# Cross-attention's split context placed in the homes of the self-attention activations, with narrower value matmuls

## The chip, the cores and the metric

The kernel runs on one core of a Trainium2 chip. A core has a matmul engine (PE, whose loading of the stationary operand is shown apart as PEld), a vector engine (DVE), a scalar engine (ACT), a general engine (POOL) and an engine that issues transfers (SP). Each engine runs its own instructions in order and waits on semaphores for the others. The metric is the device time of one execution in microseconds (us), the median of several runs; lower is better.

## The reference, cut to what matters

Eight batches of 224 rows with 1024 features (1792 rows in all) pass through two layers.

```python
x = x + xattn(layernorm(x), ctx_2048, mask)     # ctx: (8, 750, 1024)
    # scores = h @ ctx.T / 32, masked, softmax, readout = attn @ ctx
x = x + ffn(layernorm(x), ...)
    # attn = causal self-attention(rmsnorm(x, ln1)), 16 heads of 64
    # mod  = 0.1 * tanh(attn @ A)               # A: (1024, 16)
    # h    = rmsnorm(x, ln2)
    # gate = silu(h @ W_in.T + mod * (h @ A) @ B)
    # out  = x + (gate * (h @ W_up.T)) @ W_down.T   # 4096 hidden
```

The attention output is used only through `attn @ A`, so the kernel folds `Wv`, `Wo` and `A` into 16 columns for each head: the values of a head are 16 numbers for each row instead of 64.

## The kernel before, in words

All products are kept near float32 accuracy: each operand is split in a high part (rounded to fp32r) and a low part (the rest), and a product is three matmuls, high x high, high x low, low x high (`PASSES`). ACT makes the high part (a copy), DVE the low part (a subtraction).

There are four stages, each a block that ends with a barrier of all engines.

1. `fold`. PE multiplies `A` with `Wo` and the result with `Wv`. SP issues the loads in one order written out by hand: `a`, `b`, four parts of `wo`, then (after a wait for POOL's low part of `b`, semaphore `b_split`) three stores of `b`'s parts into `b_stack`, then `ln1`, `ln2`, the mask, four parts of `wv`, two tiles of x, four chunks of the context. `b` lies in 32 partitions of 2048 numbers. PE waits for `wv` part by part (line 177).
2. `cross`. 16 tiles of 112 rows, two for each batch, in a software pipeline: in one step PE does the scores of tile t (line 424), the readout of tile t-1 (line 454) and the value projection of tile t-2 (line 463). For each batch the context is loaded twice, transposed (`ctT`, class `Context`) and in rows (`cx`), and split on ACT and DVE. The normalised result `zT` of a tile (line 504, 588) is stored to DRAM, and so are its values and the residual: DVE adds the readout to `xb` (line 619, called x1 below), ACT scales `xb` into a tile of its own, `resid` (line 508), and POOL stores that (line 389). SP loads `xb` for tile t (line 343, function `load_xb`) when tile t-2's `resid` and `z` have been computed. What SP issues in a batch stands in `batch`: x tiles, six context row blocks, `xb`, mask, eight transposed chunks, `xb`. After the last batch SP issues the two weight tiles of the first head pair. POOL scales them at the end of the stage (line 663).
3. `self_attention`. All 1792 columns of `zT` lie in SBUF as four blocks of 448, two in `z_first` and two in `z_last`; SP loads them at the stage's start, each in four pieces of two feature chunks (line 776, semaphores `zz_in`). Eight head pairs; a pair has 16 quarters (x = 0 to 15), four for each block: k projection in two quarters, q projection in two (12 matmuls each, line 801). Beside each quarter's projection PE does the scores of an earlier unit (one head of one batch; lines 815, 817), the transposes of a still earlier one's probabilities (line 825) and the value matmuls of the one before that (line 836). The transposed probabilities lie in `probT`, split by ACT (line 869) and DVE (line 926). The next pair's weights are loaded by SP (`load_w`, line 658), scaled by POOL, and split by ACT and DVE (lines 669, 673) in quarters 4 and 6, between their other work.

   The value matmul takes two key tiles of 112 and 224 query columns. For the second key tile the first 112 queries see nothing (causal), and `probT` has a slot of zeros for that, set once by POOL:
   ```python
   for n, (kt, b) in enumerate(((0, 0), (1, 0), (0, 1), (1, 1))):
       nc.tensor.matmul(ps_o[v.bi][0:2 * R, 0:S], vb[..., kt, v.head, :],
                        probT[:, v.u % 2, b, (1 - kt):(3 if kt == 0 else 4):(1 if kt == 0 else 3), :], ...)
   ```
4. `ffn`. 32 hidden tiles, twice (for each half of the rows): gate, up and down products (lines 1082, 1091, 1106).

SBUF homes follow the stages: `ctT`, `cx`, `xnT`, `zT` of cross-attention have homes of their own which end with that stage, and `z_first` and `z_last` begin after it.

Of the kernel before, what the change touches and what calls it, by code (L numbers as in the profile page):

```python
# [18 lines left out]
F32 = mybir.dt.float32  # L19
# [7 lines left out]
P = 128  # L27
# [54 lines left out]
def fold(nc, dram, keep, first):  # L82
# [3 lines left out]
    with ctx:  # L86
# [13 lines left out]
        b_raw = sb("b_raw", [NF, R * P])  # L100
        b_hi, b_lo = sb("b_hi", [NF, R * P], F32R), sb("b_lo", [NF, R * P], F32R)
# [14 lines left out]
        @block.sync  # L116
        def _(sp):
            sp.dma_start(a_sb[:], dram["a"].rearrange("(c p) r -> p c r", p=P)).then_inc(a_in, 16)
            sp.dma_start(b_raw[:], dram["b"]).then_inc(b_in, 16)
            for i in range(LOADS):  # L120
                sp.dma_start(wo[:, i * LC:(i + 1) * LC, :],
                             dram["wo"][i * LC * P:(i + 1) * LC * P, :].rearrange("(c p) n -> p c n", p=P)).then_inc(wo_in[i], 16)
            sp.wait_ge(b_split, 1)
            for i, part in enumerate((b_hi, b_lo, b_hi)):
                sp.dma_start(dram["b_stack"][:, i * R:(i + 1) * R].rearrange("f r n -> f (r n)"),
                             part[:].bitcast(F32)).then_inc(b_out, 16)
# [97 lines left out]
class Context:  # L224
# [4 lines left out]
    def __init__(self, nc, dram, sb, sem):  # L229
        self.nc, self.dram = nc, dram  # L230
        self.raw = sb("ctT_raw", [P, self.RING, M])
        self.parts = sb("ctT", [P, DC, 2, MP], F32R)
        self.loaded = [sem(f"ctT_in{i}") for i in range(self.RING)]
        self.hi, self.lo, self.used = sem("ctT_hi"), sem("ctT_lo"), sem("ctT_used")
# [20 lines left out]
def cross(nc, dram, keep, first, weights):  # L255

    ctx = ExitStack()
    with ctx:
# [8 lines left out]
        cx = sb("cx", [P, MC, 2, D], F32R)  # L267
        xb = sb("xb", [TS, 2, D])
        xn = sb("xn", [TS, D])
        xnT = sb("xnT", [P, 2, DC, TS], F32R)  # L270
# [3 lines left out]
        resid = sb("resid", [TS, D])  # L274
        zT = sb("zT", [P, 2, DC, TS], F32R)
# [52 lines left out]
        def _(sp):  # L328
# [38 lines left out]
            weights.load(sp, 0, ("wk", "wq"), 0, None)  # L367

        @block.gpsimd
        def _(pool):  # L370
# [6 lines left out]
            def step(at):  # L377
# [9 lines left out]
                if tm2 is not None:  # L387
                    wait(pool, resid_ready, tm2.count())
                    pool.dma_start(dram["resid"][bass.ds(tm2.index * TS, TS), :], resid[:]).then_inc(resid_out, 16)
# [82 lines left out]
        def _(act):  # L472
# [6 lines left out]
            def step(at):  # L479
# [20 lines left out]
                if tm2 is not None:  # L500
# [6 lines left out]
                    wait(act, resid_out, (tm2.count() - 1) * 16)  # L507
                    nc.scalar.activation(resid[:], xb[:, tm2.par, :], ACT.Identity, bias=res_bias[:],
# [167 lines left out]
def self_attention(nc, dram, keep, weights, zz):  # L676
# [3 lines left out]
    with ctx:  # L680
# [15 lines left out]
        probT = sb("probT", [TS, 2, 2, 4, TS], F32R)  # L696
# [9 lines left out]
        zz_in = [[sem(f"zz_in{i}_{c}") for c in range(DC // 2)] for i in range(NB)]  # L706
# [3 lines left out]
        pt_done, pt_hi, pt_lo, pv_done, o_added, zeroed, acc_zero = (sem(n) for n in ("pt_done", "pt_hi", "pt_lo", "pv_done", "o_added", "zeroed", "acc_zero"))  # L710
# [51 lines left out]
        def _(sp):  # L762
# [24 lines left out]
        def _(pe):  # L787
            def quarter(pair, ppar, x, at):
# [40 lines left out]
                if v is not None:  # L829
# [20 lines left out]
        def _(act):  # L850
# [3 lines left out]
            def quarter(pair, ppar, x, at):  # L854
# [10 lines left out]
                if t is not None:  # L865
                    wait(act, pt_done, t.count)
                    wait(act, zeroed, 2)
                    wait(act, pv_done, t.count - 2)
                    nc.scalar.activation(probT[:, t.u % 2, 0, 1:4, :].rearrange("p b t -> p (b t)"),
# [17 lines left out]
        def _(pool):  # L887
# [3 lines left out]
            nc.gpsimd.memset(probT[:, 0, :, 0, :].bitcast(F32), 0.0).then_inc(zeroed, 1)  # L891
            nc.gpsimd.memset(probT[:, 1, :, 0, :].bitcast(F32), 0.0).then_inc(zeroed, 1)
# [6 lines left out]
        def _(dve):  # L899
# [3 lines left out]
            def quarter(pair, ppar, x, at):  # L903
# [20 lines left out]
                if t is not None:  # L924
                    wait(dve, pt_hi, t.count)
                    nc.vector.tensor_tensor(probT[:, t.u % 2, 1, 1:4, :].rearrange("p b t -> p (b t)"),
                                            ps_t[t.u % 2][0:TS, 0:3 * TS],
                                            probT[:, t.u % 2, 0, 1:4, :].rearrange("p b t -> p (b t)").bitcast(F32),
# [257 lines left out]
def program(nc, dram):  # L1186
    ctx = ExitStack()
    with ctx:
# [17 lines left out]
        weights = Weights(nc, dram, keep, sb, sem)  # L1206
        with ExitStack() as inner:
# [8 lines left out]
            first = Context(nc, dram, isb, lambda n: inner.enter_context(nc.semaphore(n)))  # L1216
            fold(nc, dram, keep, first)
            cross(nc, dram, keep, first, weights)
        weights.parts = sb("w", [P, 2, 2, 2, DC, P], F32R)
        z_first = sb("z_first", [P, NT // 2, 2, DC, TS], F32R)  # L1220
        with nc.sbuf_tensor("z_last", [P, NT // 2, 2, DC, TS], F32R) as z_last:
            self_attention(nc, dram, keep, weights, (z_first, z_last))
# [34 lines left out]
```

## Time and profile before

| | |
|---|---|
| median of 3 runs | 2843.68 us (2841.36 to 2848.64) |
| the profiled execution | 2845.53 us, span of its instructions 2843.9 us |
| PE busy | 2756.5 us, 97% of the span, 14104 matmuls |
| DVE, ACT, POOL busy | 48%, 30%, 12% |
| fold | 0 to 39.2 us |
| cross-attention | 39.2 to 444.9 us |
| self-attention | 444.9 to 945.6 us |
| FFN | 945.6 to 2843.9 us |

A busy share says how long an engine had an instruction in hand. Matmuls overlap (the next streams in while the last drains), so the printed duration of one is longer than its share of the time: what counts is the distance from the end of one to the end of the next. PE's clock has two levels, 1.2 and 2.4 GHz; the profile shows what was granted as a share of the higher one.

### The profile page before, as it was taken

What the parts mean: (1) busy time and instruction counts of PE and PEld (TensorE: products, weight loads), DVE (VectorE), ACT (ScalarE), POOL (GpSimd) and SP (SyncE); (2) the same over time, 40 slices, a digit from 0 to 9 for tenths busy, and PEclk for the clock granted to TensorE, in tenths of its full rate; (3) what the DMA queues carried; (4) which work ended last, traced back from release to release, by engine and by line L of the source; (5) the groups of instructions that cost most, each with busy time, mean ns of one, the idle gap of its engine ahead of it and who ended that gap; (6) DMA issues with size and microseconds to landing.
All of it is one profiled execution on the core that took longest, in us unless ns stands there. A gap on an engine that the chain in (4) does not pass through costs nothing.

```text
span 2843.9 us, 39643 instructions
## 1 busy us (share of the span) xinstructions
PE 2756.5 (97%) x14104; PEld 2454.2 (86%) x14104; DVE 1359.4 (48%) x2644; ACT 857.6 (30%) x1615; POOL 327.1 (12%) x221
## 2 busy tenths in 40 slices
PE   6999997999999999999999999999999999999999
PEld 3888886998989888888888888888888888888887
DVE  4877764777767433433333333333333333333333
ACT  3555543665656311111111111112111112111120
POOL 0001011100000111111111111102111111111110
PEclk8999998999999999999999999999999999999999
DMA  7777758000100311112111111152111111111111
GB/s 248 254 239 238 238 187 266 32 23 24 44 24 1 133 61 48 46 59 65 55 45 54 53 65 53 45 239 74 67 53 45 59 53 60 53 45 60 53 60 59
DMA packets 86921, 254.40 MB, mean 89 GB/s; under 512 B 9728, under 2 KB 30128, under 8 KB 86432
## 3 DMA queue, kind: packets, MB, share of 16 engines
q1 hardware_dynamic: 81184, 227.38, 24.5%
q0 software_dynamic: 5632, 25.69, 2.5%
q8 instruction: 57, 0.93, 0.1%
q14 instruction: 48, 0.39, 0.0%
HBM read 219.22 MB, written 33.82 MB: 89 GB/s over the span
## 4 chain that ended last, share of the span: by engine, by line
PE 66%; issue 0%; DVE 0%
PE ps_g L1082 22%; PE ps_u L1091 22%; PE ps_d L1106 21%; PE ps_g L1070 1%; PE ps_d L1062 0%; DVE out_acc L1171 0%
## 5 line engine op out<-in xcount | busy, mean ns | idle before, releaser
L1082 PE MATMUL ps_g<-z_first,w 128*128 128x448 f32 x3072 | 647.1, 366 | 1.5 <-PEq L680 1.5
L1091 PE MATMUL ps_u<-z_first,w 128*128 128x448 f32 x3072 | 646.1, 365 | 0.0
L1082 PEld LDWEIGHTS ps_g<-z_first,w 128*128 128x128 f32 x3072 | 578.1, 188 | 51.3 <-issue 1.6
L1106 PE MATMUL ps_d<-wd,hid 128*128 128x512 f32 x2688 | 615.9, 390 | 4.1 <-issue 4.1
L1091 PEld LDWEIGHTS ps_u<-z_first,w 128*128 128x128 f32 x3072 | 576.5, 188 | 48.9
L1106 PEld LDWEIGHTS ps_d<-wd,hid 128*128 128x128 f32 x2688 | 504.4, 188 | 109.2 <-issue 4.7
L663 POOL TENSOR_TENSOR w_raw<-w_raw,ln 128x1024 f32<-128x1024 f32 x146 | 277.5, 1904 | 1950.1 <-DMA w_raw<-in_w_in 1623.4
L1158 DVE TENSOR_TENSOR prod<-gate,ps_u 128x448 f32<-128x448 f32 x128 | 79.5, 621 | 853.5 <-PE ps_u L1091 852.6
L1171 DVE TENSOR_TENSOR out_acc<-ps_d,out_acc 128x512 f32<-128x512 f32 x448 | 309.6, 691 | 269.6 <-PE ps_d L1106 269.6
L1128 ACT ACTIVATE gate<-ps_g 128x448 f32<-128x448 f32 x128 | 69.7, 544 | 931.9 <-PE ps_g L1070 931.9
L1133 ACT ACTIVATE hid<-prod 128x448 fp32r<-128x448 f32 x128 | 74.0, 578 | 572.2 <-DVE prod L1158 572.2
L673 DVE TENSOR_TENSOR w<-w_raw,w 128x1024 fp32r<-128x1024 f32 x146 | 175.8, 1239 | 39.0 <-ACT w L669 38.9
L669 ACT ACTIVATE w<-w_raw 128x1024 fp32r<-128x1024 f32 x146 | 146.7, 1045 | 43.9 <-POOL w_raw L663 38.7
L424 PE MATMUL ps_s<-ctT,xnT 128*112 128x376 f32 x768 | 141.7, 341 | 5.5 <-DVE low L582 3.1
L454 PE MATMUL ps_r<-cx,pT 128*112 128x512 f32 (+1 forms) x576 | 144.6, 411 | 1.9 <-DVE pT L568 1.9
L424 PEld LDWEIGHTS ps_s<-ctT,xnT 128*112 128x112 f32 x768 | 132.9, 179 | 6.9 <-issue 5.8
L454 PEld LDWEIGHTS ps_r<-cx,pT 128*112 128x112 f32 (+1 forms) x576 | 104.4, 184 | 35.5 <-DVE pT L568 2.1
L876 ACT ACTIVATE prob<-prob,low 112x112 f32<-112x112 f32 (+1 forms) x256 | 109.1, 427 | 77.3 <-DVE low L919 77.1
L801 PE MATMUL ps_k<-z_first,w 128*128 128x448 f32 x384 | 90.4, 384 | 20.6 <-DMA z_first<-zT_dram 13.3
L1162 DVE TENSOR_TENSOR hid<-prod,hid 128x448 fp32r<-128x448 f32 x128 | 80.4, 628 | 41.3 <-ACT hid L1133 41.3
L801 PEld LDWEIGHTS ps_k<-z_first,w 128*128 128x128 f32 x384 | 73.0, 198 | 29.4 <-issue 19.5
L1150 DVE TENSOR_TENSOR wd<-wd_raw,wd 128x1024 fp32r<-128x1024 f32 x65 | 93.2, 1434 | 3.9 <-ACT wd L1121 3.9
(135 smaller groups left out, 2476.7 us busy)
## 6 DMA issues: line engine op xcount, KB each, us to landing
w_raw<-in_w_in SPq DMA_DIRECT2D x65, 512.0 KB, 3.3
w_raw<-in_w_up SPq DMA_DIRECT2D x65, 512.0 KB, 4.4
wd_raw<-in_w_down SPq DMA_DIRECT2D x65, 512.0 KB, 3.3
ctT_raw<-in_ctxT SPq DMA_DIRECT2D x64, 375.0 KB, 6.9
ctx_raw<-in_ctx SPq DMA_DIRECT2D x40, 512.0 KB, 7.9
zT_dram<-zT POOLq DMA_DIRECT2D x16, 896.0 KB, 5.3
xa<-in_x SPq DMA_DIRECT2D x16, 448.0 KB, 8.3
xb<-in_x SPq DMA_DIRECT2D x16, 448.0 KB, 7.3
```

The lines of the kernel that those rows point to most:

```text
L424: last = nc.tensor.matmul(ps_s[0:TS, m, 0:MH], xnT[:, u, c, :], ctT[:, c, v, m * MH:(m + 1) * MH], start=(c == 0 and i == 0), stop=(c == D ...
L454: last = nc.tensor.matmul(ps_r[0:TS, h, :], pT[rows_of(m), u, m, :], cx[rows_of(m), m, v, h * 512:(h + 1) * 512], start=(m == 0 and i == 0 ...
L663: self.nc.gpsimd.tensor_tensor(self.raw[:, i], self.raw[:, i], self.keep[norm][:].unsqueeze(2).to_broadcast([P, DC, P]), ALU.mult).then_in ...
L669: self.nc.scalar.activation(self.parts[:, slot, i, 0], self.raw[:, i], ACT.Copy).then_inc(self.hi, 1)
L673: self.nc.vector.tensor_sub(self.parts[:, slot, i, 1], self.raw[:, i], self.parts[:, slot, i, 0].bitcast(F32)).then_inc(self.lo, 1)
L801: last = nc.tensor.matmul(ps_p[i][:, 0:BW], w[:, ppar, i, a, c, :], zz[blk // 2][:, blk % 2 * BT:(blk % 2 + 1) * BT, b, c, :], start=(c == ...
L876: nc.scalar.activation(prob[:, s.u, keys_of(qt)], prob[:, s.u, keys_of(qt)], ACT.Exp, bias=low[:, s.u, qt:qt + 1], scale=-1.0, accum_out=t ...
L1082: nc.tensor.matmul(ps_g[b][:, 0:BW], gu[:, k % 2, 0, u, c, :], z(v, c), start=(c == 0 and i == 0), stop=False)
L1091: last = nc.tensor.matmul(ps_u[b][:, 0:BW], gu[:, k % 2, 1, u, c, :], z(v, c), start=(c == 0 and i == 0), stop=(c == DC - 1 and i == 2))
L1106: last = nc.tensor.matmul(ps_d[(k // 2 * ADDS + at) % 4][:], hid[:, k + g, u, j * P:(j + 1) * P], wd[:, k + g, v, h * 512:(h + 1) * 512], ...
L1150: nc.vector.tensor_sub(wd[:, k, 1], wd_raw[:], wd[:, k, 0].bitcast(F32)).then_inc(wd_lo, 1)
L1171: nc.vector.tensor_tensor(part, ps_d[(k // 2 * ADDS + at) % 4][:], part, ALU.add).then_inc(added, 1)
```

## The change

- `z_first` and `z_last` are allocated before cross-attention. `ctT` and `xnT` become views into `z_first`; `cx` and `zT` views into `z_last`.
- `resid` goes: ACT scales `xb` in place (after a wait for `z`, which reads the same tile), POOL stores `xb`, and SP loads the next `xb` into that home after the store of tile t-2 has landed (`resid_out`).
- At the end of cross-attention's SP program, after the last tile's scores are done, SP loads blocks 0 and 1 of `zT` into `z_first`. The self-attention stage loads only blocks 2 and 3; the values of the first pair and the weights of the second are issued after block 2 instead of after block 1.
- `probT` has three slots instead of four. The second key tile's value matmuls write 112 columns instead of 224; the order of the four becomes (0,0), (1,0), (1,1), (0,1). The zero slots, their two memsets and ACT's wait for them go.
- In `fold`, `b` lies in 128 partitions of 512 numbers instead of 32 of 2048.

```diff
-        b_raw = sb("b_raw", [NF, R * P])
+        BQ = R * P * NF // P
+        b_raw = sb("b_raw", [P, BQ])
...
-            sp.dma_start(b_raw[:], dram["b"]).then_inc(b_in, 16)
+            sp.dma_start(b_raw[:], dram["b"].rearrange("f (q n) -> (f q) n", n=BQ)).then_inc(b_in, 16)
...
-        self.parts = sb("ctT", [P, DC, 2, MP], F32R)
+        self.parts = home[:, 0:DC * 2 * MP].rearrange("p (c o m) -> p c o m", c=DC, o=2)
...
-        cx = sb("cx", [P, MC, 2, D], F32R)
+        cx = keep["z_last"][:].rearrange("p t o c n -> p (t o c n)")[:, 0:MC * 2 * D].rearrange("p (m o d) -> p m o d", m=MC, o=2)
...
-        xnT = sb("xnT", [P, 2, DC, TS], F32R)
+        xnT = tail(keep["zz"][0], DC * 2 * MP)
...
-        resid = sb("resid", [TS, D])
-        zT = sb("zT", [P, 2, DC, TS], F32R)
+        zT = tail(keep["z_last"], MC * 2 * D)
...
             def load_xb(t):
-                wait(sp, resid_ready, t.count() - 2)
-                wait_alone(sp, z_ready, t.count() - 2, passed["sp"])
+                wait_alone(sp, resid_out, (t.count() - 2) * 16, passed["sp"])
...
             weights.load(sp, 0, ("wk", "wq"), 0, None)
+            sp.wait_ge(ctT_used, NT * DC)
+            for i in range(2):
+                sp.wait_ge(zT_out, 16 * BT * (i + 1))
+                for c in range(0, DC, 2):
+                    sp.dma_start(keep["zz"][0][:, i * BT:(i + 1) * BT, :, c:c + 2].bitcast(F32),
+                                 dram["zT"][:, i * BT:(i + 1) * BT, :, c:c + 2]).then_inc(keep["zz_in"][i][c // 2], 16)
...
-                    wait(act, resid_out, (tm2.count() - 1) * 16)
-                    nc.scalar.activation(resid[:], xb[:, tm2.par, :], ACT.Identity, bias=res_bias[:],
+                    wait(act, z_ready, tm2.count())
+                    nc.scalar.activation(xb[:, tm2.par, :], xb[:, tm2.par, :], ACT.Identity, bias=res_bias[:],
                                          scale=res_scale[:]).then_inc(resid_ready, 1)
...
-        probT = sb("probT", [TS, 2, 2, 4, TS], F32R)
+        probT = sb("probT", [TS, 2, 2, 3, TS], F32R)
...
-            for i in range(NB):
+            for i in range(2, NB):
+                for c in range(0, DC, 2):
+                    sp.dma_start(zz[1][:, (i - 2) * BT:(i - 1) * BT, :, c:c + 2].bitcast(F32),
+                                 dram["zT"][:, i * BT:(i + 1) * BT, :, c:c + 2]).then_inc(zz_in[i][c // 2], 16)
                 if i == 2:
                     load_v(0, 0)
                     load_w(1)
-                for c in range(0, DC, 2):
-                    sp.dma_start(zz[i // 2][:, i % 2 * BT:(i % 2 + 1) * BT, :, c:c + 2].bitcast(F32),
-                                 dram["zT"][:, i * BT:(i + 1) * BT, :, c:c + 2]).then_inc(zz_in[i][c // 2], 16)
...
-                    for n, (kt, b) in enumerate(((0, 0), (1, 0), (0, 1), (1, 1))):
-                        last = nc.tensor.matmul(ps_o[v.bi][0:2 * R, 0:S],
+                    for n, (kt, b) in enumerate(((0, 0), (1, 0), (1, 1), (0, 1))):
+                        last = nc.tensor.matmul(ps_o[v.bi][0:2 * R, kt * TS:S],
                                                 vb[:, vpar, v.blk * BT + v.bi * 2 + kt, v.head, :],
-                                                probT[:, v.u % 2, b, (1 - kt):(3 if kt == 0 else 4):(1 if kt == 0 else 3), :],
+                                                probT[:, v.u % 2, b, 2 * kt:kt + 2, :],
```

## Rows read from the trace of the kernel before

**Rows 1.** Busy time by stretch: PE, PEld, DVE, ACT, POOL, PEclk, DMA share, GB/s.
```profile
444.90:484.00 39.10, 28.26 (x126) 23.68 (x127) 14.81 (x33) 14.70 (x30) 5.98 (x6) 0.81 1.06 323
945.60:2843.90 1898.30, 1890.39 (x8976) 1684.55 (x8976) 702.37 (x902) 330.95 (x455) 245.29 (x130) 1.00 0.19 66
```

**Rows 2.** Timeline of fold: start us, us, engine line, idle before with its releaser.
```profile
6.95 4.49 POOL L152 TENSOR_TENSOR b_lo<-b_raw,b_hi 32x2048 fp32r<-32x2048 f32 x1 [4.43 <-ACT b_hi L193]
...
29.30 1.92 PE L177 MATMUL ps_wvT<-wv,woa 128*32 128x512 f32 x8 [0.64 <-DMA wv<-in_wv]
...
32.12 1.92 PE L177 MATMUL ps_wvT<-wv,woa 128*32 128x512 f32 x8 [0.90 <-DMA wv<-in_wv]
```

**Rows 3.** Busy time by stretch, the four microseconds in fold with low DMA share.
```profile
16.00:20.00 4.00, 4.00 (x11) 0.87 (x9) 0.00 (x0) 1.70 (x8) 0.00 (x0) 1.00 0.71 163
```

**Rows 4.** DMA issues of the page: KB each, median us from issue to landing.
```profile
xb<-in_x SPq DMA_DIRECT2D x16, 448.0 KB, 7.3
...
resid_dram<-resid POOLq DMA_DIRECT2D x16, 448.0 KB, 3.4
```

**Rows 5.** Timeline of cross-attention: one step of its loop, and its tail.
```profile
240.01 0.53 POOL L389 DMA_DIRECT2D resid_dram<-resid  x1 [5.45 <-ACT resid L508]
...
247.08 0.33 SPq L343 DMA_DIRECT2D xb<-in_x  x1
...
400.83 0.53 POOL L389 DMA_DIRECT2D resid_dram<-resid  x1 [7.05 <-ACT resid L508]
...
425.48 1.28 DVE L619 SCALAR_TENSOR_TENSOR xb<-ps_r,gain,xb 112x1024 f32<-112x1024 f32 x1 [6.71 <-PE ps_r L454]
```

**Rows 6.** Timeline of the first 40 us of self-attention.
```profile
444.97 15.55 SPq L776 DMA_DIRECT2D z_first<-zT_dram  x8
...
446.09 2.36 DVE L673 TENSOR_TENSOR w<-w_raw,w 128x1024 fp32r<-128x1024 f32 x2 [5.71 <-ACT w L669]
...
450.01 2.58 PE L801 MATMUL ps_k<-z_first,w 128*128 128x448 f32 x6 [10.66 <-DMA z_first<-zT_dram]
...
458.33 1.49 PE L801 MATMUL ps_k<-z_first,w 128*128 128x448 f32 x6 [1.47 <-DMA z_first<-zT_dram]
...
463.90 0.43 SPq L658 DMA_DIRECT2D w_raw<-in_wk  x1
...
469.57 1.49 PE L801 MATMUL ps_k<-z_first,w 128*128 128x448 f32 x6 [0.80 <-DMA z_first<-zT_dram]
...
472.48 1.89 POOL L663 TENSOR_TENSOR w_raw<-w_raw,ln 128x1024 f32<-128x1024 f32 x1 [25.20 <-DMA w_raw<-in_wk]
...
479.74 0.43 PE L815 MATMUL ps_s<-k_high,q_stack 128*112 128x112 f32 x1 [2.68 <-DVE low L919]
...
482.84 4.02 PE L801 MATMUL ps_k<-z_last,w 128*128 128x448 f32 x12
```

**Rows 7.** Groups of instructions, line 836: count, busy us, mean ns, idle before.
```profile
L836 PE MATMUL ps_o<-probT,vb 112*32 112x224 f32 x512 | 82.4, 283 | 4.6 <-DVE probT L926 4.4
...
L836 PEld LDWEIGHTS ps_o<-probT,vb 112*32 112x32 f32 x512 | 51.1, 110 | 9.1 <-DVE probT L926 8.4
```

**Rows 8.** Timeline of PE over one steady quarter of self-attention.
```profile
515.96 0.45 PE L825 MATMUL ps_pt<-ident,prob 112*112 112x112 f32 x3
516.18 0.64 PE L836 MATMUL ps_o<-probT,vb 112*32 112x224 f32 x4
516.66 2.62 PE L801 MATMUL ps_k<-z_first,w 128*128 128x448 f32 x12
519.12 0.21 PE L815 MATMUL ps_s<-k_high,q_stack 128*112 128x112 f32 x1
```

**Rows 9.** Timeline of ACT, DVE and PE after that k projection.
```profile
519.32 2.23 ACT L863 ACTIVATE k_high<-ps_k 64x448 fp32r<-64x448 f32 x4 [1.59 <-PE ps_k L801]
...
522.76 0.50 DVE L926 TENSOR_TENSOR probT<-ps_pt,probT 112x336 fp32r<-112x336 f32 x1
...
523.32 0.64 PE L836 MATMUL ps_o<-probT,vb 112*32 112x224 f32 x4
```

More of the change, by code:

```diff
@@ L99, in fold @@
         v_cols, a_cols = keep["v_cols"], keep["a_cols"]
-        b_raw = sb("b_raw", [NF, R * P])
-        b_hi, b_lo = sb("b_hi", [NF, R * P], F32R), sb("b_lo", [NF, R * P], F32R)
+        BQ = R * P * NF // P
+        b_raw = sb("b_raw", [P, BQ])
+        b_hi, b_lo = sb("b_hi", [P, BQ], F32R), sb("b_lo", [P, BQ], F32R)
         mask8 = sb("mask8", [TS, B, M], U8)
@@ L124, in _ @@
             for i, part in enumerate((b_hi, b_lo, b_hi)):
-                sp.dma_start(dram["b_stack"][:, i * R:(i + 1) * R].rearrange("f r n -> f (r n)"),
+                sp.dma_start(dram["b_stack"][:, i * R:(i + 1) * R].rearrange("f r n -> f (r n)").rearrange("f (q n) -> f q n", n=BQ),
                              part[:].bitcast(F32)).then_inc(b_out, 16)
@@ L227, with __init__ @@
     RING = 4
-    def __init__(self, nc, dram, sb, sem):
+    def __init__(self, nc, dram, sb, sem, home):
         self.nc, self.dram = nc, dram
         self.raw = sb("ctT_raw", [P, self.RING, M])
-        self.parts = sb("ctT", [P, DC, 2, MP], F32R)
+        self.parts = home[:, 0:DC * 2 * MP].rearrange("p (c o m) -> p c o m", c=DC, o=2)
         self.loaded = [sem(f"ctT_in{i}") for i in range(self.RING)]
@@ L266, in cross @@
         ctx_raw = sb("ctx_raw", [P, CXR, D])
-        cx = sb("cx", [P, MC, 2, D], F32R)
+        cx = keep["z_last"][:].rearrange("p t o c n -> p (t o c n)")[:, 0:MC * 2 * D].rearrange("p (m o d) -> p m o d", m=MC, o=2)
         xb = sb("xb", [TS, 2, D])
         xn = sb("xn", [TS, D])
-        xnT = sb("xnT", [P, 2, DC, TS], F32R)
+        flat = lambda z: z[:].rearrange("p t o c n -> p (t o c n)")
+        tail = lambda z, n: flat(z)[:, n:n + 2 * DC * TS].rearrange("p (o c n) -> p o c n", o=2, c=DC)
+        xnT = tail(keep["zz"][0], DC * 2 * MP)
         prob = sb("prob", [TS, 2, MPP])
@@ L388, in step @@
                     wait(pool, resid_ready, tm2.count())
-                    pool.dma_start(dram["resid"][bass.ds(tm2.index * TS, TS), :], resid[:]).then_inc(resid_out, 16)
+                    pool.dma_start(dram["resid"][bass.ds(tm2.index * TS, TS), :], xb[:, tm2.par, :]).then_inc(resid_out, 16)
                     wait(pool, zT_lo, tm2.count())
@@ L705, in self_attention @@
         ps_o = [pb("ps_o0", [P, 512]), pb("ps_o1", [P, 512])]
-        zz_in = [[sem(f"zz_in{i}_{c}") for c in range(DC // 2)] for i in range(NB)]
+        zz_in = keep["zz_in"]
         vb_in = [sem("vb_in0"), sem("vb_in1")]
@@ L709, in self_attention @@
         s_done, low_ready, exp_done, rinv_ready, prob_ready = (sem(n) for n in ("s_done", "low_ready2", "exp_done2", "rinv_ready2", "prob_ready"))
-        pt_done, pt_hi, pt_lo, pv_done, o_added, zeroed, acc_zero = (sem(n) for n in ("pt_done", "pt_hi", "pt_lo", "pv_done", "o_added", "zeroed", "acc_zero"))
+        pt_done, pt_hi, pt_lo, pv_done, o_added, acc_zero = (sem(n) for n in ("pt_done", "pt_hi", "pt_lo", "pv_done", "o_added", "acc_zero"))
         k_zero = sem("k_zero")
@@ L866, in quarter @@
                     wait(act, pt_done, t.count)
-                    wait(act, zeroed, 2)
                     wait(act, pv_done, t.count - 2)
-                    nc.scalar.activation(probT[:, t.u % 2, 0, 1:4, :].rearrange("p b t -> p (b t)"),
+                    nc.scalar.activation(probT[:, t.u % 2, 0].rearrange("p b t -> p (b t)"),
                                          ps_t[t.u % 2][0:TS, 0:3 * TS], ACT.Copy).then_inc(pt_hi, 1)
@@ L890, in _ @@
             pool.wait_ge(k_zero, 2)
-            nc.gpsimd.memset(probT[:, 0, :, 0, :].bitcast(F32), 0.0).then_inc(zeroed, 1)
-            nc.gpsimd.memset(probT[:, 1, :, 0, :].bitcast(F32), 0.0).then_inc(zeroed, 1)
             with pool.Fori(1, HP) as pair:
@@ L925, in quarter @@
                     wait(dve, pt_hi, t.count)
-                    nc.vector.tensor_tensor(probT[:, t.u % 2, 1, 1:4, :].rearrange("p b t -> p (b t)"),
+                    nc.vector.tensor_tensor(probT[:, t.u % 2, 1].rearrange("p b t -> p (b t)"),
                                             ps_t[t.u % 2][0:TS, 0:3 * TS],
-                                            probT[:, t.u % 2, 0, 1:4, :].rearrange("p b t -> p (b t)").bitcast(F32),
+                                            probT[:, t.u % 2, 0].rearrange("p b t -> p (b t)").bitcast(F32),
                                             ALU.subtract).then_inc(pt_lo, 1)
@@ L1206, in program @@
         weights = Weights(nc, dram, keep, sb, sem)
+        z_first = sb("z_first", [P, NT // 2, 2, DC, TS], F32R)
+        keep["zz_in"] = [[sem(f"zz_in{i}_{c}") for c in range(DC // 2)] for i in range(NB)]
         with ExitStack() as inner:
@@ L1215, in program @@
             keep["xa_in"] = [inner.enter_context(nc.semaphore(f"xa_in{i}")) for i in range(2)]
-            first = Context(nc, dram, isb, lambda n: inner.enter_context(nc.semaphore(n)))
+            first = Context(nc, dram, isb, lambda n: inner.enter_context(nc.semaphore(n)),
+                            z_first[:].rearrange("p t o c n -> p (t o c n)"))
             fold(nc, dram, keep, first)
+            late = ExitStack()
+            z_last = late.enter_context(nc.sbuf_tensor("z_last", [P, NT // 2, 2, DC, TS], F32R, side="right"))
+            keep["zz"], keep["z_last"] = (z_first, z_last), z_last
+            keep["sb"] = isb
             cross(nc, dram, keep, first, weights)
         weights.parts = sb("w", [P, 2, 2, 2, DC, P], F32R)
-        z_first = sb("z_first", [P, NT // 2, 2, DC, TS], F32R)
-        with nc.sbuf_tensor("z_last", [P, NT // 2, 2, DC, TS], F32R) as z_last:
+        with late:
             self_attention(nc, dram, keep, weights, (z_first, z_last))
```

## Prediction

> **What bounds the kernel now.** The page comes first: PE is busy for 97% of the span, in every stage, so time can come only from stretches in which PE waits, runs at its lower clock, or does work that it need not do. The busy time by stretch says where those are. In the FFN PE is busy for 1890.4 of 1898.3 us at a granted clock of 1.00 [rows 1]; the change touches nothing there, and two thirds of the time stay. At the start of self-attention PE is busy for 28.3 of 39.1 us at 0.81 [rows 1]: this is the worst stretch. The timeline then tells why it waits there and in fold [rows 2, 6], and one quarter of the steady loop, read from end to end, tells what a value matmul costs [rows 8].
>
> **The change part by part.**
>
> *Fold.* SP holds everything behind `b_split`, which POOL sets at 6.95 + 4.49 = 11.44 us [rows 2]. With 512 numbers a partition instead of 2048, POOL's step is a quarter, 4.49 / 4 = 1.1 us, so SP goes on at least 3.4 us earlier (ACT's copy before it shrinks too; I don't count it). What that buys is seen at PE: two waits for `wv`, 0.64 and 0.90 us, 1.54 together [rows 2]. More can't be had, since PE's chain before the first `wv` matmul does not move. Transfers bound the loads: between 16 and 20 us the transfer engines are 0.71 busy [rows 3], 0.29 x 4 = 1.2 us lost while SP issues late; that hole is what closes. So between 1.2 and 1.54: I take **1.4 us**. If the 128 pieces of `b` are slower than 32, `b_split` still has those 3.4 us in hand: 0 at worst.
>
> *Cross-attention.* The views change addresses, not shapes, and ACT's new wait for `z` is on work that DVE does before the scale that ACT waits for already: nothing. The new wait is SP's, for the residual store of tile t-2. In the loop the store is issued at 240.01 and lands 3.4 us later, at 243.4; SP reaches that tile's load at 247.08 [rows 4, 5]. Not yet a wait, by 3.7 us. Behind it on SP stand the mask, an x tile and eight context chunks, and behind those ACT's and DVE's splits. In the tail there is a real one: the store goes out at 400.83, so the last `xb` load can't leave before 404.2 and lands 7.3 us later, at 411.5; x1 of that tile starts at 425.48 and waited for PE [rows 4, 5]. 14 us cover it. The eight loads of `zT` follow, from about 405. Eight of them took SP 15.55 us to issue [rows 6], so they are out by 421, and the last lands some 10 us later at most, before the barrier at 444.97. Their cost is what they do to the tail's own stores; those are 448 to 896 KB against 14 us of cover. I take 0, with -0.5 and +2 as ends.
>
> *Start of self-attention.* PE begins at 450.01 after a wait for the first `zT` load; the weights have been split since 446.09 + 2.36 / 2 = 447.3 [rows 6]. With blocks 0 and 1 in place, PE starts at 447.3. The 24 k matmuls of block 0 ended at 458.33 + 1.49 = 459.82, 9.8 us after the start, of which 1.47 is a wait for a load, and a piece like it before the 12 matmuls between is some 0.3 [rows 6]; the other 8.0 stay, since they hold PE's lower clock just after idling (the first 6 took 2.58, the last 6 1.49). So k ends at 455.3: **4.5 us**. The load wait of block 1, **0.8** [rows 6], goes too.
>
> Then comes the larger piece. PE runs until 479.74 - 2.68 = 477.06, waits for DVE, and begins its next projection only at 482.84 [rows 6]. In steady state two quarters lie between the value matmuls at 516.18 and those at 523.32 [rows 8, 9], 3.57 us each; without the projection (519.28 - 516.82 = 2.46) the rest of a quarter takes 1.1 us. So 482.84 - 477.06 - 1.1 = **4.7 us** are lost. After the wait the clock is down: the 12 matmuls at 482.84 take 4.02 us where 12 take 2.62 at full clock [rows 6, 8], **1.4** more. What comes last here is the second pair's weights: issued at 463.90, scaled by POOL from 472.48 [rows 6], with ACT's and DVE's split of them ahead of the softmax in their order. After the change SP issues four loads (half of 15.55, 7.8 us) and one value load (463.90 - 460.52, 3.4) before these weights: at 444.97 + 11.2 = 456.2, 7.7 us earlier, while PE comes only 5.3 earlier. The wait shrinks by 2.4 us, about all of the 2.68 that PE saw; with it the clock holds. I leave 0.7 for what remains. Sum 4.5 + 0.8 + 4.7 + 1.4 - 0.7 = **10.7 us**. If the weights come no earlier, only 5.3 of it come; 12 at best.
>
> *Value matmuls.* 128 units with four each. Transposes end at 515.96 + 0.45 = 516.41, the four value matmuls at 516.18 + 0.64 = 516.82: 0.103 us each for 224 columns [rows 8]. Two of four now have 112. From one side, half the columns is half the time, 0.052; a 112-column score matmul ends 0.05 us after the projection (519.33 after 519.28), which says the same [rows 8]. From the other side, the weight load of one value matmul is shown with 0.110 [rows 7], longer than 0.103: if that paced, nothing would come. The score has the same width and larger weights, so it is the nearer row: 0.057, or 0.046 x 256 = 11.8 us in all. Not all of it arrives. In every fourth unit PE's value matmul follows directly on DVE: k projection ends at 519.28, ACT's high parts, DVE's low parts and `probT` end at 523.26, PE goes at 523.32 [rows 9]. That chain doesn't shorten, so of one of four gains about half is lost: 32 x 0.046 = 1.5. PE's waits for `probT`, 4.4 us now [rows 7], grow by about 1, and the last units, with no projection beside them, gain nothing, 0.4. So 11.8 - 2.9 = **8.9 us**. The ends are 0 and 11.8. Removing two memsets and ACT's wait for them is off the path: 0.
>
> The Trainium skill (TensorE: Matmul & The Clock Gate, "Back-to-back issue gap") speaks against the narrow matmul: in a stream of weight load and matmul pairs it gives about 81 ns for 128 columns, where the columns alone would be 53. By that the saving is an estimated (103 - 81) x 256 = 5.6 us and not 11.8. The score's 0.05 [rows 8] is against it, though that one follows a wide matmul; no row here has narrow matmuls in a row on 32 stationary columns.
>
> *Sum.* 1.4 + 0 + 10.7 + 8.9 = 21.0 us. Made against the profiled execution: 2845.53 - 21.0 = 2824.5, its span 2843.9 - 21.0 = 2822.9. The median of the runs lies 1.85 us under the profiled execution, so the median after is 2843.68 - 21.0 = **2822.7 us**.
>
> **Rivals.**
>
> *A: the value matmuls' weight loads set the pace, or DVE and ACT do.* For it: the 110 ns of a load [rows 7], and the chain above, at its limit once in four. Against: projections load 128 columns each and run 0.205 apart, and the score takes 0.05 [rows 8]. Then 0 to 3 of the 8.9 come: 2843.68 - 12.1 - 1.5 = 2830.1.
>
> *A2: a narrow pair of load and matmul has a floor between.* Halfway from 0.052 to 0.103 is 0.078: 0.025 x 256 = 6.4, less about 2.4 as above, 4.0: 2843.68 - 12.1 - 4.0 = 2827.6. The score speaks against it, but there one narrow matmul stands behind a wide one. (The rule of the skill cited above would be this case.)
>
> *B: the stall at 477 moves instead of going.* ACT meets the pair's weights a few us earlier as well, and the blocks' order puts more transfers ahead of the values. Then PE starts early and waits longer, the clock drops as before: 5.3 instead of 10.7, 2828.1.
>
> *C, the other side: SP's wait for the residual's store becomes the loop's bound.* A store that lands over 3.7 us later than now holds the mask, x and eight context chunks behind it, and these feed ACT and DVE in each of 14 steps. To cancel the gain it must cost 21 / 14 = 1.5 us a step, thus land over 5 us late and find no further cover. At 2 us a step: 2843.7 - 21 + 28 = 2850.7. Against it: the median landing is 3.4 us, and the load's data are used 14 us later [rows 4, 5].
>
> *D: the change doesn't do what it says.* If `z_first` loads in the tail hold up the last stores by 5 us for each of three tiles and the narrow matmuls give 1, then 2843.7 - 21 + 15 + 7.9 = 2845.6. Against it: 14 us of cover in the tail [rows 5].
>
> **How the numbers follow.** Forecast 0.68, A 0.07, A2 0.08, B 0.10, C 0.03, D 0.04. The forecast's own terms reach from -1.5 - 0.5 - 12 - 11.8, which is 2818, to about 2828; PE's clock after an idle stretch may return some us earlier or later, 2 us to either side. The range that leaves out under 2 in 10 reaches over A, A2 and B: 2815 to 2831. A measurement tells 0.3% (8.5 us) from no change: faster than 2835.2 are the forecast, A, A2 and B, 0.93; C is slower, 0.03; the rest is the same, 0.04.
>
> **What would show it.** The waits of PE for `wv` in fold gone and cross-attention beginning about 1.4 us earlier; cross-attention as long as before within 1 us; no wait of PE for `z_first`, the first k matmul some 2.4 us after the barrier; no wait of some us about 30 us into the stage and no lower clock there; value matmuls about 0.32 us for four and a quarter of 3.48 us instead of 3.57. The prediction is wrong if the tail is longer, if PE still waits for DVE before the second pair, or if the quarter stays above 3.54.

## The result, and the profile after

The changed kernel takes 2819.16 us (median of 4 runs, 2814.57 to 2820.57) where the kernel before took 2842.52 us beside it (4 runs, 2840.48 to 2848.64): ratio 0.9911, 95% interval 0.9892 to 0.9931. All ratios below are to the kernel before, timed beside the kernel named. The difference of the medians is 23.4 us; 21.0 were forecast, and 2819.16 lies inside the range. The profiled execution after took 2820.57 us, with a span of 2818.9.

First the busy time by stretch of the changed kernel: the hole in fold's transfers, the same 39.1 us of self-attention's start, and the FFN. Columns as in [rows 1].

```profile
16.00:20.00 4.00, 4.00 (x11) 0.94 (x10) 0.00 (x0) 0.77 (x4) 0.00 (x0) 1.00 1.06 294
...
438.50:477.60 39.10, 36.20 (x195) 33.00 (x196) 23.13 (x65) 21.52 (x50) 9.18 (x6) 0.90 0.88 266
...
918.70:2818.00 1899.30, 1892.30 (x8976) 1685.97 (x8976) 701.65 (x902) 330.77 (x455) 244.49 (x130) 1.00 0.19 66
```

In fold the transfer engines are busy without a hole (1.06 for 0.71 [rows 3]). At the start of self-attention PE is busy for 36.2 us instead of 28.3, at 0.90 instead of 0.81 [rows 1]. The FFN is what it was.

The timeline of the changed kernel, from the loads in cross-attention's tail to the first projection on block 2, against [rows 6]:

```profile
399.72 22.83 SPq L373 DMA_DIRECT2D z_first<-zT_dram  x8
...
438.50 5.42 SPq L780 DMA_DIRECT2D z_last<-zT_dram  x4
...
440.90 7.50 PE L808 MATMUL ps_k<-z_first,w 128*128 128x448 f32 x24 [8.04 <-DVE w L680]
...
446.34 0.44 SPq L665 DMA_DIRECT2D w_raw<-in_wk  x1
...
455.12 3.75 POOL L670 TENSOR_TENSOR w_raw<-w_raw,ln 128x1024 f32<-128x1024 f32 x2 [14.88 <-DMA w_raw<-in_wk]
...
465.41 2.61 PE L808 MATMUL ps_k<-z_last,w 128*128 128x448 f32 x12
```

PE starts 2.4 us after the barrier (438.50 to 440.90) where it needed 5.0; what it waits for is now the split of the weights, and all 24 k matmuls come in one piece. Block 2's first twelve follow at 465.41, in 2.61 us and with no wait ahead; that is 26.9 us after the barrier. Before, they came 37.9 us after it, behind a wait of 2.68 for DVE, and took 4.02.

One steady quarter on PE, against [rows 8], and the value matmuls' groups, against [rows 7]:

```profile
507.39 0.45 PE L832 MATMUL ps_pt<-ident,prob 112*112 112x112 f32 x3
507.61 0.54 PE L843 MATMUL ps_o<-probT,vb 112*32 112x224 f32 x4
507.99 2.60 PE L808 MATMUL ps_k<-z_first,w 128*128 128x448 f32 x12
...
511.43 2.62 PE L808 MATMUL ps_k<-z_first,w 128*128 128x448 f32 x12
```

```profile
L843 PE MATMUL ps_o<-probT,vb 112*32 112x224 f32 (+1 forms) x512 | 69.2, 258 | 4.2 <-DVE probT L930 3.8
...
L843 PEld LDWEIGHTS ps_o<-probT,vb 112*32 112x32 f32 x512 | 44.4, 110 | 10.8 <-DVE probT L930 8.6
```

Transposes end at 507.84, value matmuls at 508.15: four in 0.31 us, where before it was 0.41 [rows 8]. The weight load still shows 110 ns although the four now end 0.08 us apart in the mean, so its printed duration was never what paced them. Busy time fell from 82.4 to 69.2 us, 13.2 us.

### The profile page after: what moved, and what is told of

Its sections match the earlier page's. It is cut to its first block, busy times and chain, and to the rows that moved or that the text cites. A ratio compares the mean times of both kernels' runs of the same rounds, so it can differ in the third digit from the quotient of the medians.

```text
span 2818.9 us, 39633 instructions
## 1 busy us (share of the span) xinstructions
PE 2743.4 (97%) x14104; PEld 2442.5 (87%) x14104; DVE 1354.7 (48%) x2644; ACT 854.0 (30%) x1615; POOL 322.5 (11%) x219
## 4 chain that ended last, share of the span: by engine, by line
PE 67%; issue 0%; DVE 0%
PE ps_g L1086 22%; PE ps_u L1095 22%; PE ps_d L1110 22%; PE ps_g L1074 1%; PE ps_d L1066 0%; DVE out_acc L1175 0%
## 5 line engine op out<-in xcount | busy, mean ns | idle before, releaser
L431 PE MATMUL ps_s<-z_first 128*112 128x376 f32 x768 | 142.6, 343 | 5.8 <-DVE low L589 3.1
L461 PE MATMUL ps_r<-z_last,pT 128*112 128x512 f32 (+1 forms) x576 | 141.1, 404 | 0.6 <-DVE pT L575 0.6
L431 PEld LDWEIGHTS ps_s<-z_first 128*112 128x112 f32 x768 | 133.9, 180 | 7.1 <-issue 5.8
L461 PEld LDWEIGHTS ps_r<-z_last,pT 128*112 128x112 f32 (+1 forms) x576 | 102.2, 180 | 33.1 <-DVE pT L575 0.8
```

Source lines behind the costliest of these rows:

```text
L431: last = nc.tensor.matmul(ps_s[0:TS, m, 0:MH], xnT[:, u, c, :], ctT[:, c, v, m * MH:(m + 1) * MH], start=(c == 0 and i == 0), stop=(c == D ...
L461: last = nc.tensor.matmul(ps_r[0:TS, h, :], pT[rows_of(m), u, m, :], cx[rows_of(m), m, v, h * 512:(h + 1) * 512], start=(m == 0 and i == 0 ...
```

## Where the time went, by stage

Worked out from the starts of PE's instructions in each profiled run, in us. Fold: span start to the first score matmul, with PE's first matmul set at 7.55. Cross: first score matmul to last value projection. Start: from there to block 2's first projection. Rest: from there to the FFN's first matmul. FFN: from there to PE's last matmul. Medians of the runs in the last column; three kernels ran once.

| kernel | fold | cross | start | rest | FFN | median us |
|---|---|---|---|---|---|---|
| before | 47.7 | 391.4 | 43.8 | 462.8 | 1894.1 | 2842.52 |
| after | 46.1 | 386.4 | 32.9 | 453.4 | 1896.0 | 2819.16 |
| after_again | 46.1 | 387.3 | 32.9 | 449.4 | 1896.3 | 2818.48 |
| fold_only | 46.4 | 391.8 | 44.4 | 458.9 | 1895.9 | one run |
| narrow_only | 46.7 | 390.4 | 44.1 | 449.9 | 1893.9 | 2830.97 |
| wide_values | 46.7 | 386.7 | 33.0 | 460.7 | 1895.7 | 2828.55 |
| late_loads | 46.9 | 382.1 | 44.3 | 450.3 | 1893.6 | 2829.30 |
| in_place | 46.9 | 387.0 | 43.9 | 461.0 | 1893.6 | one run |
| weights_last | 46.2 | 392.8 | 44.7 | 450.8 | 1896.4 | one run |
| unrolled | 46.2 | 391.3 | 32.9 | 436.2 | 1896.0 | 2808.29 |
| unrolled_mate | 46.0 | 387.5 | 32.8 | 434.8 | 1893.5 | 2805.86 |
| std_first | 45.9 | 390.1 | 32.8 | 448.2 | 1893.6 | 2820.09 |
| unrolled_std | 46.4 | 393.0 | 32.5 | 434.7 | 1893.4 | 2806.43 |

Read it by column. "Start" knows two values, 44 and 33. "Rest" has three levels: 459 to 463 with wide value matmuls, 448 to 453 with narrow ones, 435 to 436 with narrow ones and the loop written out. "Cross" has no such levels.

## The experiments

**One part at a time.** Four kernels separate the change's parts.

*narrow_only*: the kernel before with the three-slot probT.

```
-  for n, (kt, b) in enumerate(((0, 0), (1, 0), (0, 1), (1, 1))):
-      nc.tensor.matmul(ps_o[v.bi][0:2 * R, 0:S], ..., probT[:, v.u % 2, b, (1 - kt):(3 if kt == 0 else 4):(1 if kt == 0 else 3), :], ...
+  for n, (kt, b) in enumerate(((0, 0), (1, 0), (1, 1), (0, 1))):
+      nc.tensor.matmul(ps_o[v.bi][0:2 * R, kt * TS:S], ..., probT[:, v.u % 2, b, 2 * kt:kt + 2, :], ...
```

> The kernel before with one edit: the three-slot probT, so that the second key tile's two value matmuls write 112 columns each. The loads and the fold are those of before. The forecast's term: four value matmuls in 0.32 us instead of 0.37, a steady quarter of 3.48 instead of 3.57, about 9 us less than before (0.3%). Rival A (weight loads or the chains of ACT and DVE set the quarter): 0 to 3 us less. Rival A2 (a floor under each pair of load and matmul): about 4 us less. The 29.6 us stall at the loop's first instructions and the wait for block 0's columns stay as they were.

2830.97 us against 2841.5, ratio 0.9960 (0.9946 to 0.9974): 10.5 us less. "Start" stays at 44.1. (The stall of 29.6 us that this expectation and that of late_loads name stands in no row: PE's wait there is 2.68 us in the kernel before [rows 6], in a quarter 8.5 us long.) Rivals A and A2 fall: 3 and 4 us lie outside the interval (7 to 15 us less).

*wide_values*: the changed kernel with those lines turned back.

> The changed kernel with the value matmuls as before (four slots in probT, all four 224 columns wide); the new split of the context and the loads in cross-attention's tail stay. My terms: the fold 1.4 us and self-attention's start 10.7 us less than before, so 12 us less, or 17 us if the 5 us by which the changed kernel's cross-attention was shorter belongs to the loads. If the value matmuls gave the whole gain, no more than 3 us less than before. The start of self-attention shows the same rows as in the changed kernel; quarters are back at 3.56 us.

2828.55 us, 0.9948 (0.9935 to 0.9962): 13.0 us less than before, near the 12 expected without the 5 us of cross-attention. "Start" is at 33.0, "rest" at 460.7. The two halves add up: 10.5 + 13.0 = 23.5 for the whole change's 23.4.

*late_loads*: the changed kernel without the loads in the tail.

```
-  sp.wait_ge(ctT_used, NT * DC)
-  for i in range(2): ... dma_start(keep["zz"][0][...], dram["zT"][...])
...
-  for i in range(2, NB):
+  for i in range(NB):
```

> The changed kernel with the loads in cross-attention's tail taken out: all four blocks load at the stage's start in the order of before. The narrow value matmuls and the new split stay. My terms: about 10.7 us more than the changed kernel, with the 29.6 us stall of the first loop instructions back. The rival for the 5 us that cross-attention lost against the forecast: if the tail loads did that, cross-attention is back at about 405.7 us and the sum is 15 us more; if it varies from run to run, cross-attention has any length between 400 and 406 us here.

2829.30 us, 0.9958 (0.9944 to 0.9972): 10.1 more than the changed kernel's 2819.16 (the two were not timed side by side), 10.7 expected. Its start is that of before but for some tenths (a wait of 3.5 for 2.68, twelve matmuls in 4.13 for 4.02); PE's waits and two rows of the timeline:

```profile
PE ps_k L802 <- DMA z_first<-zT_dram: 12.8, 4, 10.6
PE ps_s L816 <- DVE low L917: 3.5, 1, 3.5
```

```profile
439.92 2.58 PE L802 MATMUL ps_k<-z_first,w 128*128 128x448 f32 x6 [10.62 <-DMA z_first<-zT_dram]
...
473.34 4.13 PE L802 MATMUL ps_k<-z_last,w 128*128 128x448 f32 x12
```

Cross-attention took 382.1 us here, the shortest of all, without any load in its tail: the tail loads do not shorten it.

*fold_only*: b in 128 partitions for its split, on the kernel before.

```
-  b_raw = sb("b_raw", [NF, R * P])
+  BQ = R * P * NF // P
+  b_raw = sb("b_raw", [P, BQ])
... (b_hi, b_lo, the load and the stores likewise)
```

> The kernel before with b laid out in 128 partitions for its split, nothing else. Forecast: cross-attention starts 1.4 us earlier than in the kernel before (at about 37.8 us of the span instead of 39.25), with no wait of PE for the folded weights, and everything behind it is as before. If the fold's end also shortens cross-attention (the 5 us that I did not forecast), cross-attention takes about 401 us; if not, 404 to 406 us.

The first score matmul comes 1.3 us earlier than in the profile of before (46.4 for 47.7), and cross-attention is as long as before (391.8). But waits for `wv` remain, 0.25 and 0.99 us, which I had excluded. PE's timeline, first in fold_only, then in the changed kernel:

```profile
25.57 1.95 PE L178 MATMUL ps_wvT<-wv,woa 128*32 128x512 f32 x16 [0.72 <-ACT woa L206]
27.76 1.92 PE L178 MATMUL ps_wvT<-wv,woa 128*32 128x512 f32 x8 [0.25 <-DMA wv<-in_wv]
30.67 1.92 PE L178 MATMUL ps_wvT<-wv,woa 128*32 128x512 f32 x8 [0.99 <-DMA wv<-in_wv]
```

```profile
26.44 6.08 PE L178 MATMUL ps_wvT<-wv,woa 128*32 128x512 f32 x32 [0.72 <-ACT woa L206]
```

In fold_only the granted clock is 1.00 in all three stretches, and 16 matmuls with two parts of `wv` at hand take as long (1.95 us) as 8 with one part (1.92): of the 16, four start within 0.05 us and the next four some 0.4 us later; of the 8, two at a time do. In the changed kernel the waits are gone, but the 32 take 6.08 us instead of twice 1.95: the granted clock is 0.73 over that stretch, 0.50 from 27 to 29 us.

**The start: whose weights?** *weights_last* moves the second pair's values and weights behind block 3's loads.

```
   for i in range(2, NB):
       ... load block i ...
-      if i == 2:
+      if i == 3:
           load_v(0, 0)
           load_w(1)
```

> The changed kernel with one line moved: the second pair's values and weights are issued on SP after the loads of block 3 instead of between blocks 2 and 3. In the changed kernel they go out at 446.3 and the next loads take SP from 447.3 to 459.4, so they leave some 13 us later; their split had some 5 us in hand. If the second pair's weights are what PE waited for at the loop's first projections (my term of 4.7 us and the 1.4 of lower clock), that wait is back with about 8 us and a lower clock behind it, 8 to 10 us in all. If the loop's start itself or the blocks of zT set it, nothing changes there (0 to 1 us).

"Start" goes from 32.9 to 44.7, 11.9 us more, somewhat over what was expected. The barrier is at 445.01 here, so the weights go out 18.6 us after it (7.8 in the changed kernel) and POOL scales them 29.1 us after it (16.6). The 5 us in hand were less, since the softmax stands behind the weights' split and PE needs it before block 2. SP, POOL, ACT and DVE, then PE:

```profile
463.65 0.44 SPq L665 DMA_DIRECT2D w_raw<-in_wk  x1
...
474.08 3.74 POOL L670 TENSOR_TENSOR w_raw<-w_raw,ln 128x1024 f32<-128x1024 f32 x2 [27.33 <-DMA w_raw<-in_wk]
...
476.00 1.06 ACT L676 ACTIVATE w<-w_raw 128x1024 fp32r<-128x1024 f32 x1 [12.03 <-POOL w_raw L670]
...
477.09 1.82 DVE L680 TENSOR_TENSOR w<-w_raw,w 128x1024 fp32r<-128x1024 f32 x1 [12.36 <-ACT w L676]
```

```profile
480.89 0.43 PE L822 MATMUL ps_s<-k_high,q_stack 128*112 128x112 f32 x1 [9.78 <-DVE low L923]
...
483.81 3.99 PE L808 MATMUL ps_k<-z_last,w 128*128 128x448 f32 x12
```

The wait on PE names DVE's `low`, as before [rows 6], but the source is the load: ACT stood 12.03 us waiting for POOL's scaled weights and DVE 12.36 for ACT's part of their split, both ahead of the softmax in these engines' order, and POOL began 10.4 us after the load had been issued. The lower clock comes back with it (12 matmuls in 3.99 us). So the stall is the weights' place in SP's order, and neither the loop's first jump nor the blocks.

**Cross-attention's 5 us.** *in_place* puts the new residual and SP's new wait into the kernel before, with the places in SBUF untouched.

```
-  wait(sp, resid_ready, t.count() - 2)
-  wait_alone(sp, z_ready, t.count() - 2, passed["sp"])
+  wait_alone(sp, resid_out, (t.count() - 2) * 16, passed["sp"])
-  nc.scalar.activation(resid[:], xb[:, tm2.par, :], ...
+  nc.scalar.activation(xb[:, tm2.par, :], xb[:, tm2.par, :], ...
```

> The kernel before with one edit in cross-attention: the residual is written in place into xb, ACT waits for z instead of the last store, and SP's load of xb waits for the residual's store (the waits of the changed kernel), while every tile keeps its place of before. Cross-attention (first score matmul to last value matmul) took 391.4, 390.4 and 391.8 us in three kernels without the new homes and waits, and 386.4, 386.7 and 382.1 in three with them. If the waits are the cause, it takes 382 to 387 here; if the places in SBUF are, 390 to 392.

Cross-attention took 387.0 us in this one run. By itself that would have put the cause in the waits. *after_again* and the later kernels with the same cross-attention say otherwise:

> The changed kernel once more, unaltered, for what varies from one execution to the next and as the mate of the kernel without the loop. If cross-attention's length is a property of the kernel, it is again within 2 us of 386.4; if its waits and half-clock stretches fall differently each time, anything from 382 to 391. The two idle stretches of PE at the loop's turns (9.94 us each in the changed kernel's profile) come again.

2818.48 us, 0.9905 (0.9878 to 0.9932), cross-attention 387.3. By itself that would have counted for a property of the kernel; the later kernels decide. With the same code in this stage, cross-attention took 386.4, 387.3, 386.7, 392.8, 391.3 and 387.5 us (after, after_again, wide_values, weights_last, unrolled, unrolled_mate). The spread of 6.4 us covers the 5 us that I had set out to explain. The mean of the six is 388.7 and that of the three with neither waits nor places 391.2; whether 2.5 us of it belong to the change is open. The medians speak for less: beside narrow_only, late_loads has the new fold and the new cross-attention and is 1.7 us shorter, of which fold is about 0.8. Some 1 us is left, inside the noise.

*std_first* tests what makes the length vary: ACT takes the square root ahead of the last two chunks' split, DVE takes xn ahead of their low parts (ACT's part of the edit is shown).

```
-  first.split_high(act, t.batch + 1)
+  first.split_high(act, t.batch + 1, range(DC - 2))
   ...
   nc.scalar.activation(std[:], ve[:], ACT.Sqrt).then_inc(std_ready, 1)
+  if odd and t1 is not None:
+      first.split_high(act, t.batch + 1, range(DC - 2, DC))
```

> The changed kernel with another order on ACT and DVE in cross-attention's odd steps: ACT takes the square root for the norms before the split of context chunks 6 and 7 (not behind it), and DVE takes the reciprocal and xn of the next step ahead of the low parts of those two chunks and of z. Theory: cross-attention's length varies (382 to 393 us with the same code) because PE waits 1.6 to 2.5 us for xn in six to eight steps, behind chunks whose landing varies, and falls to half clock after some of them. Then these waits shrink by 1 to 1.6 us each, some of the half-clock stretches go, and cross-attention takes 378 to 384 us, 5 to 10 us less in the median. Rival: PE waits for the low parts of chunks 6 and 7 instead, and the length stays at 382 to 393 us or grows by up to 5.

2820.09 us, 0.9922 (0.9909 to 0.9936), cross-attention 390.1: no gain. The rival holds. PE's longest group of waits in cross-attention, of the changed kernel and then of std_first:

```profile
PE ps_t L443 <- DVE xn L565: 10.3, 7, 2.2
```

```profile
PE ps_s L431 <- DVE z_first L252: 13.0, 7, 2.8
```

The wait moved from xn to the context's low parts. The same place in the step, in after_again and in std_first, with ACT's and DVE's split of the last chunks there:

```profile
225.22 2.27 PE L431 MATMUL ps_s<-z_first 128*112 128x376 f32 x12
229.53 0.96 PE L443 MATMUL ps_t<-ident,xn 112*128 112x112 f32 x8 [2.04 <-DVE xn L565]
```

```profile
226.04 0.83 ACT L247 ACTIVATE z_first<-ctT_raw 128x750 fp32r<-128x750 f32 x1 [0.60 <-DMA ctT_raw<-in_ctxT]
...
228.87 1.78 DVE L252 TENSOR_TENSOR z_first<-ctT_raw,z_first 128x750 fp32r<-128x750 f32 x2
...
229.86 3.37 PE L431 MATMUL ps_s<-z_first 128*112 128x376 f32 x12 [2.84 <-DVE z_first L252]
233.03 1.49 PE L443 MATMUL ps_t<-ident,xn 112*128 112x112 f32 x8
```

In after_again the granted clock stays at 1.00 behind the wait, in std_first it is 0.64 during the twelve scores. The landing of the last chunk holds ACT for 0.60 us here; ACT has split it by 226.87, and DVE begins the low parts 2.0 us later, with xn (and `vout`, which waits for ACT) ahead in its order. So the order on DVE is part of the new wait. That no order of ACT and DVE would shorten the stage is not shown, and neither is what makes its length vary.

**A faster version.** The changed kernel's largest remaining wait in self-attention stood at the two turns of its loop over pairs. *unrolled* writes the loop out on PE, ACT and DVE.

```
-  with eng.Fori(2, HP - 1, 2) as pair:
+  for pair in range(2, HP, 2):
```

> The changed kernel with self-attention's loop over pairs written out on PE, ACT and DVE (SP's and POOL's loops stay), so that these engines never jump back. PE has two idle stretches of 9.94 us there, near 668 and 787 us, with 4.3 us of lower clock behind each. If the jump is the cause, both go: 2 x 14.2 = 28 us less at best, and some of it is lost where instructions must be brought in anyway; I expect 15 to 28 us less than the changed kernel. If the stretches come from the pair's loads or weights, they stay in place and the time is the same within 3 us.

2808.29 us, 0.9867 (0.9844 to 0.9890), beside after_again's 2818.48 on the same chip: 10 us less. The lower end of my 15 to 28 was not reached. The 9.94 us in my expectation was a misreading that no row bears out: PE's idle time is 4.0 us a turn, in two pieces. The changed kernel's turn near 668 us, its waits of that kind, and the same place of the pair in unrolled:

```profile
663.05 0.54 PE L843 MATMUL ps_o<-probT,vb 112*32 112x224 f32 x4
665.93 1.08 PE L808 MATMUL ps_k<-z_first,w 128*128 128x448 f32 x4 [2.34 <-issue]
668.66 3.35 PE L808 MATMUL ps_k<-z_first,w 128*128 128x448 f32 x8 [1.64 <-issue]
```

```profile
PE ps_k L808 <- issue: 8.0, 4, 2.3
```

```profile
663.49 2.61 PE L808 MATMUL ps_q<-z_last,w 128*128 128x448 f32 x12
666.95 2.60 PE L808 MATMUL ps_k<-z_first,w 128*128 128x448 f32 x12
670.39 2.62 PE L808 MATMUL ps_k<-z_first,w 128*128 128x448 f32 x12
```

Two idle pieces, 2.34 and 1.64 us, released by nothing that the profile shows, then eight matmuls in 3.35 us at a granted clock of 0.50. The two quarters around a turn take 5.97 + 7.74 and 5.69 + 8.02 us instead of 4 x 3.45: 13.6 us in both turns. Written out, "rest" falls from 453.4 and 449.4 to 436.2 and 434.8.

The transfers of the queue that brings instructions show what happens at the turn. From 655 to 675 us, in the changed kernel and then in unrolled (transfers, MB, share of the 16 engines):

```profile
q8 instruction: 4, 0.07, 1.3%
```

```profile
q8 instruction: 1, 0.02, 0.3%
```

Elsewhere in the pairs such a transfer of 16 KB comes some 17 us after the last, and PE does not stop for it. At the changed kernel's first turn they come at 663.24, 666.33 and 670.27. Each of the 40 idle pieces in the ten profiles with the loop in place (four in each) has one that begins 0.4 to 1.2 us ahead of it and ends 1.2 to 1.8 us before PE goes on.

*unrolled_std* and *unrolled_mate*:

> The two edits together: self-attention's loop written out, and the square root ahead of the last two chunks. They lie in different stages, so the gains add: 10 us from the loop by the last medians, and what the other edit gives by itself (5 to 10 us, or nothing): 2800 us, or 2808 if the second gives nothing.

> The kernel with the loop written out once more, as the mate of the combined one on the same chip: 2800 to 2810 us, self-attention from the second pair's first projection to the FFN's first matmul again about 436 us (431.9 + 4.3), without an idle stretch of PE over 1 us; cross-attention anywhere from 382 to 393 us.

2806.43 us, 0.9880 (0.9864 to 0.9896), and 2805.86 us, 0.9873 (0.9858 to 0.9888): the other order in cross-attention adds nothing here either. The loop written out is the fastest version, 10 to 13 us under the changed kernel; with std_first's order in both, on one chip, it is worth 13.7.

## Why the prediction was right, point by point

- **Fold, 1.4 us: about 0.8.** Half of the mechanism holds: the hole in the transfers closed. But three profiles with the old split start their scores 46.7 to 47.7 us in (mean 47.1), ten with the new one 45.9 to 46.9 (mean 46.3); the two ranges overlap. The step that failed is my lower bound, 1.2 us from the transfer engines' lost time: it assumed that PE keeps its clock and is ready when `wv` lands. In three profiles with the new split PE still waits for `wv` (1.24 us in fold_only and unrolled, 1.03 in unrolled_std). In the other seven it waits for none, but takes 5.5 to 6.9 us for the 32 matmuls that take 3.9 at full clock.
- **Cross-attention, 0: not contradicted, but my test was too sharp.** I set "as long as before within 1 us" from one profile; the same code varies by 6.4 us. SP's new wait costs the loop nothing, and rival C falls, by two rows of the changed kernel's timeline and two of its DMA issues: the store goes out at 236.72, lands 3.4 us later by the median, and SP reaches the load 3.8 us after that, against 3.7 before [rows 4, 5]. In the 13 loads before the last one this lead is 3.1 to 3.8 us; only the last load goes out with the landing (0.02 us after it).

```profile
236.72 0.53 POOL L396 DMA_DIRECT2D resid_dram<-xb  x1 [5.35 <-ACT xb L515]
...
243.91 0.33 SPq L344 DMA_DIRECT2D xb<-in_x  x1
```

```profile
xb<-in_x SPq DMA_DIRECT2D x16, 448.0 KB, 7.0
resid_dram<-xb POOLq DMA_DIRECT2D x16, 448.0 KB, 3.4
```

- **The tail loads, rival D: no cost.** SP took 22.83 us to issue the eight, not 15.55; why, no row shows. From the last tile's first score to the last value projection it is 50.3 us before, 50.7 after, and 50.6 in late_loads, which has no loads there.
- **Start of self-attention, 10.7: 11.5.** From 43.8 to 32.9 us up to block 2's first projection, 10.9. The parts come out a little above the forecast: up to block 1's first projection 25.5 - 20.5 = 4.9 us (4.5 forecast), from there to block 2 18.3 - 12.3 = 6.0 (0.8 + 4.7 - 0.7 = 4.8). The forecast's 1.4 for the lower clock lies behind that point. The twelve matmuls there do take 2.61 us instead of 4.02, but PE then waits again, 0.41 us for DVE's `q_stack` and less for what follows, and the quarter falls only from 4.96 to 4.40: 0.6 of the 1.4 came. Rival B, the stall that moves, was wrong because the weights go out 7.8 us after the barrier and not 18.9, a lead of 11.1 us (7.7 forecast); weights_last takes it away and the stall is back.
- **Value matmuls, 8.9: 10 to 11.** Medians of the four quarters of a block went from 3.554, 3.569, 3.561, 3.555 us to 3.452, 3.454, 3.521, 3.459: 0.353 a block, 11.3 us over 32. Three quarters gain 0.10 each; the third, which the chain of ACT and DVE holds, gains 0.04, as forecast with one half lost. Two terms were mis-sized: the 1.0 us of growing waits for probT (they went from 4.4 to 3.8 us [rows 7]), and the 0.046 us that a narrow matmul gains, which is 0.05 (four take 0.31 us instead of 0.41). By "rest", four kernels with wide and six with narrow matmuls and the loop in place differ by 460.8 - 450.3 = 10.5 us; narrow_only's medians give 10.5.
- **Rival A2, a floor under narrow pairs.** Two narrow matmuls now stand side by side, and the four take 0.31 us: 2 x 0.103 + 2 x 0.052. The rule of the Trainium skill (TensorE: Matmul & The Clock Gate, "Back-to-back issue gap"), about 81 ns a pair at 128 columns, does not hold for 112 columns on 32-column weights; the trace decides.
- **Sum.** 0.8 + 0 + 11.5 + 11.3 = 23.6 us by these terms, 23.4 by the medians, 21.0 forecast. The forecast gave the value matmuls and the start too little and fold too much, which in part cancels. That the terms meet the medians this closely is luck: the two profiles themselves differ by 25.0 us, 1.6 + 5.0 + 10.9 + 9.4 - 1.9 by the table's columns, and cross-attention, "rest" and the FFN vary by some us between profiles of the same code.

## What to carry to other kernels

When a wait is named by the softmax's `low`, look at what stands ahead of it in that engine's order: here it was a weight load issued 17 us earlier, and one line's place in it was worth 11.9 us. Before a stage's length is explained from one profile, see how much the same code varies there; 5 us in 390 lay inside it. When an order is changed to remove a wait, ask what ends last behind it: std_first traded 10.3 us of one wait for 13.0 of another.

## What the runs showed of the hardware

A turn of the loop costs PE 4.0 us of waiting in the changed kernel's profile (3.1 to 4.2 in all ten with the loop) and, with the lower clock behind it, 6.8 us; written out, no such wait is left. The Trainium skill (Runtime: NRT & Kernel Launch, "Instruction fetch mechanics") says that a jump to code which is not resident stops the engine for a fetch, and names this as a reason to write loops out. The traces agree with it: unrolled has no such wait, and all 40 idle pieces at turns follow a transfer of 16 KB on an instruction queue. Which engine's code it carries the trace does not say, and unrolled writes the loop out on three engines at once; PE's turn by itself was not measured.

The FFN takes 1893.4 to 1894.1 us in seven profiles and 1895.7 to 1896.4 in six, with the same code on either side (unrolled 1896.0, unrolled_mate 1893.5). What decides it was not looked into.
